# A graph network kernel: order of sums and queries in the edge loop, issue of the first loads, marks of segments, and place of the node stage's loads

**Profile.** How to read it: one execution, slowest core, us unless ns; L and a number is a source line. 1 busy time by engine, 2 the same in 40 slices (tenths; PEclk the granted TensorE clock), 3 DMA queues, 4 the chain that set the end, 5 groups by cost and what they waited for, 6 DMA issues and landing times. The chain is left out here.

```text
span 3309.4 us, 80093 instructions
## 1 busy us (share of the span) xinstructions
PE 2534.2 (77%) x11256; PEld 1925.2 (58%) x11257; DVE 2626.4 (79%) x4907; ACT 2299.1 (69%) x9425; POOL 1683.8 (51%) x1699
## 2 busy tenths in 40 slices
PE   5977777777787778788778877878873856899960
PEld 3545555555565555556556655656651646788850
DVE  5657788888888888888888888888876855788956
ACT  1238788888888888888888888888881024577740
POOL 2147777777776666666666666666630005000016
PEclk8999999999999999999999999999995568899985
DMA  7457777777777777777777676676647027111112
GB/s 166 144 172 225 223 225 233 226 227 216 222 221 219 218 211 212 206 212 211 209 203 210 200 208 199 191 202 199 196 123 102 1 50 92 55 44 45 44 29 79
DMA packets 356334, 551.94 MB, mean 167 GB/s; under 512 B 128096, under 2 KB 247262, under 8 KB 356037
## 3 DMA queue, kind: packets, MB, share of 16 engines
q0 software_dynamic: 130224, 419.32, 43.1%
q1 hardware_dynamic: 224997, 129.25, 16.1%
q10 hardware_dynamic: 816, 0.79, 0.1%
HBM read 506.24 MB, written 42.92 MB: 166 GB/s over the span
## 5 line engine op out<-in xcount | busy, mean ns | idle before, releaser
L662 POOL DMA_INDIRECT arena<-kv_tab,arena x1564 | 1534.7, 981 | 719.9 <-issue 466.0
L762 ACT ACTIVATE arena<-arena 128x64 f32 x7072 | 1740.0, 334 | 96.3 <-ACT arena L782 59.0
L802 PE MATMUL psum<-arena 128*128 (+1 forms) x3536 | 881.6, 392 | 265.2 <-DVE arena L689 218.0
L810 PE MATMUL psum<-arena 128*128 128x260 f32 x3536 | 862.3, 390 | 46.2 <-ACT arena L762 33.5
L802 PEld LDWEIGHTS psum<-arena 128*128 128x128 f32 x3536 | 638.3, 190 | 402.5 <-issue 319.4
L810 PEld LDWEIGHTS psum<-arena 128*128 128x128 f32 x3536 | 657.2, 191 | 212.9 <-issue 73.3
L689 DVE TENSOR_TENSOR arena<-arena,psum 128x1024 f32<-128x1024 f32 x442 | 539.7, 1221 | 66.0 <-POOLq L652 52.2
L693 DVE TENSOR_REDUCE arena<-arena 128x16 f32<-128x1024 f32 x442 | 536.8, 1215 | 7.6
L682 DVE TENSOR_TENSOR arena<-arena 128x512 f32<-128x512 f32 x442 | 302.1, 683 | 0.0
L749 DVE SCALAR_TENSOR_TENSOR arena<-arena,psum 128x260 f32 (+1 forms) x221 | 106.9, 484 | 244.8 <-PE psum L810 244.6
L1427 POOL DMA_INDIRECT arena<-al_tab,arena x51 | 64.4, 1262 | 414.6 <-PEq L1417 399.4
(11 more groups left out here) (221 smaller groups left out, 2159.9 us busy)
## 6 DMA issues: line engine op xcount, KB each, us to landing
arena<-dst_pad SPq DMA_DIRECT2D x442, 128.0 KB
arena<-kv_tab,arena POOLq DMA_INDIRECT x1564
kv_tab<-arena SPq DMA_DIRECT2D x51, 224.0 KB
arena<-code_tab SPq DMA_DIRECT2D x442, 2.0 KB
arena<-flag_tab SPq DMA_DIRECT2D x442, 8.0 KB
part_tab<-arena SPq DMA_DIRECT2D x442, 4.1 KB
xt_tab<-arena SPq DMA_DIRECT2D x1, 6422.8 KB, 72.3
xt_tab<-arena SPq DMA_DIRECT2D x51, 125.9 KB
```

What stands on the lines that cost most here:

```text
L662: pool.indirect_dma_start(out=kv[:, u, g, :], out_offset=None, in_=T.kv_tab[:, :], in_offset=bass.IndirectOffsetOnAxis(ap=c.source[:, e, g ...
L762: o = nc.scalar.activation(pv[:, b, g, h, 0:D], kv[:, bass.ds(buffer, 1), g, F + h * D:F + (h + 1) * D].rearrange("p a d -> p (a d)"), ACT ...
L802: o = nc.tensor.matmul(qe[h][:, g, :], hot_w[:, h, g * P:(g + 1) * P], qw, start=True, stop=True)
L810: o = nc.tensor.matmul(sums[h], hot_e[:, u % NE3, g, :], pv[:, b, g, :, :].rearrange("p h w -> p (h w)"), start=(g == 0), stop=(g == G - 1))
```

**Starting point.**

- median of 3 executions: 3332.52 us (3322.58 to 3337.17)
- profiled execution, its span: 3311.16 us, 3309.4 us
- busy share: PE, DVE, ACT, POOL: 77%, 79%, 69%, 51%
- edge loop: about 250 to 2480 us, 10.1 us a turn
- merge stage's first and last work on DVE: 2486.8, 2672.0 us
- node stage: first work on DVE, first tile's work: 2672.7, 2693.1 us
- GpSimd between two gathers of the loop: 0.30 us
- node stage: wait for a later row of h: 6.55 us
- granted TensorE clock, edge loop: 0.99 to 1.00

**Reference program.**

```
h  = relu(layernorm(x));  q, k, v = h@Wq, h@Wk, h@Wv
e  = (k[src] . q[dst]) / 16                 # per edge and head
a  = softmax of e over the edges of one dst
ft = segment_sum(v[src] * a, dst)           # per node
r  = layernorm(ft + h)*g + b
y  = layernorm(r + prelu(r@W1 + b1)@W2 + b2)*g + b
x  = x + y
h  = relu(layernorm(x));  xt = h@weight
s  = softmax over heads of leaky_relu(xt[row].attn_l + xt[col].attn_r)   # first 6250 edges only
out = x + (sum over heads of s * xt[col]), repeated for the 4 heads
```

**Change tried.** Five things. In the edge loop TensorE sums up the odd step before it makes the even queries, and SyncE loads the node numbers of a step one turn earlier, by the next turn's word (`ea_next`). In the front SyncE issues two of the five loads of X, and GpSimd the other three, the tail and the edge lists, between six shares of the clearing of q that was one memset. In the merge the marks that keep segments apart (`far`, `first`, `last`, `node`) are built on strips of 8 partitions x 221 columns ahead of the picks by matmul, added to the peaks through one more matmul, instead of on 4 x 1768 behind the picks. The node stage's weights, indices, first two rows of h and its setup on VectorE move into the merge, in SBUF at the end of the arena; the partial sums' load stands first in SyncE's list there.

```diff
@@ front stage
         @block.sync
-            for k in range(LOADS):
-                rows = T.x[k * PER * R:(k + 1) * PER * R, :].rearrange("(t p) f -> p t f", p=R)
-                for share in (slice(0, EVEN), slice(EVEN, R)):
-                    sp.dma_start(X[share, k * PER:(k + 1) * PER, :], rows[share]).then_inc(c.x_in[k], 16)
...
+            for k in range(OWN):
+                load_x(sp, k)
...
         @block.gpsimd
-            nc.gpsimd.memset(c.q[96:P, 0:NT, :], 0.0).then_inc(q_clear, 1)
-            pool.wait_ge(q_clear, 1)
...
+            clear_q(pool, 0)
+            for k in range(OWN, LOADS):
+                load_x(pool, k)
+                clear_q(pool, k - OWN + 1)
+            pool.wait_ge(tail_set, 1)
+            pool.dma_start(X[0:TAIL, NT - 1, :], T.x[(NT - 1) * R:N, :]).then_inc(c.x_in[LOADS], 16)
             pool.wait_ge(pads_set, 3)
+            for lst, tile in ((T.dst, dst_i), (T.src, src_i)):
+                pool.dma_start(tile[:, 0:NCH - 1, :], lst[0:(NCH - 1) * P * P].rearrange("(c p f) -> p c f", p=P, f=P)).then_inc(edges_in, 16)
...
@@ edge stage
         @block.sync
                 def load_nodes(h):
-                    s, u = 2 * i + h, 2 * m + h
+                    s, u = 2 * i + 2 + h, 2 * m + 2 + h
                     wait(sp, hot_w_ready, s - NN + 1)
-                    sp.dma_start(nodes[:, u % NN, :], T.dst_pad[bass.ds(ea[h] * EG, EG)].partition_broadcast(P)).then_inc(nodes_in[u % NN], 16)
+                    sp.sem_inc(load_begins, 1)
+                    sp.dma_start(nodes[:, u % NN, :], T.dst_pad[bass.ds(ea_next[h] * EG, EG)].partition_broadcast(P)).then_inc(nodes_in[u % NN], 16)
...
         @block.tensor
                     nc.tensor.transpose(shiftT, shift[:, :], c.ident[0:SC, 0:SC]).then_inc(shiftT_ready, 1)
+                if old:
+                    sum_up(2 * i - 3, 2 * m - 3, 2 * (m % 2) + 1, 1)
                 if within(i, 0, NP - 1):
                     queries(2 * i + 2, 0, even)
-                if old:
-                    sum_up(2 * i - 3, 2 * m - 3, 2 * (m % 2) + 1, 1)
                 if fresh:
                     sum_up(2 * i - 2, 2 * m - 2, 2 * b1, 0)
...
@@ merge stage
         @block.sync
+            sp.wait_ge(pads_set, 1)
+            sp.dma_start(parts[:, 0:ET - 1, :], T.part_tab[0:(ET - 1) * P, :].rearrange("(t p) f -> p t f", p=P)).then_inc(parts_in, 16)
...
+                sp.dma_start(tile, src, allow_slow_non_contiguous=True).then_inc(w_in, 16)
...
         @block.vector
+            link(nc.vector.tensor_copy(strip[:, :, :], c.codes))
+            link(nc.vector.tensor_scalar(far, first_code, float(R), P - 1.0, ALU.max, ALU.min))
+            link(nc.vector.tensor_tensor(far, far, first_code, ALU.not_equal))
+            link(nc.vector.tensor_scalar(fines[:, :, 0], far, -BIG, None, ALU.mult))
...
+            v.wait_ge(fines_summed, 1)
+            nc.vector.tensor_tensor(c.peaks.rearrange("p a e -> p (a e)"), c.peaks.rearrange("p a e -> p (a e)"), fines_ps, ALU.add).then_inc(peaks_set, 1)
...
-            link(nc.vector.tensor_scalar(far, first_code, float(R), P - 1.0, ALU.max, ALU.min))
-            link(nc.vector.tensor_tensor(far, far, first_code, ALU.not_equal))
-            link(nc.vector.scalar_tensor_tensor(first, far, -BIG, first, ALU.mult, ALU.add))
...
@@ node stage
         @block.vector
-            v.wait_ge(w_in, 16 * 10)
-            link(nc.vector.memset(eps, EPS))
...
-                    link(nc.vector.tensor_tensor(attw, wx[:, k, 0:F], att[:, d, :], ALU.mult))
```

More of the change, by code:

```diff
@@ L198, in front_phase @@
     shares = [slice(0, PER), slice(PER, NT)]
+    OWN = 2
+    SHARES = 6
+    SHARE = -(-NT // SHARES)
     LISTS_AT = 9
@@ L215, in front_phase, with clear_q @@
         block = ctx.enter_context(nc.Block())
+        def clear_q(pool, k):
+            if k == 0:
+                pool.wait_ge(iotas, 3)
+            else:
+                pool.wait_ge(q_clear, k)
+            nc.gpsimd.memset(c.q[96:P, k * SHARE:min((k + 1) * SHARE, NT), :], 0.0).then_inc(q_clear, 1)
         def clear(pool, k):
@@ L220, in clear, with load_x @@
             nc.gpsimd.memset(c.acc[:, k * PER * F:(k + 1) * PER * F], 0.0).then_inc(acc_clear, 1)
+        def load_x(eng, k):
+            rows = T.x[k * PER * R:(k + 1) * PER * R, :].rearrange("(t p) f -> p t f", p=R)
+            for share in (slice(0, EVEN), slice(EVEN, R)):
+                eng.dma_start(X[share, k * PER:(k + 1) * PER, :], rows[share]).then_inc(c.x_in[k], 16)
         @block.sync
         def _(sp):
-            for k in range(LOADS):
-                rows = T.x[k * PER * R:(k + 1) * PER * R, :].rearrange("(t p) f -> p t f", p=R)
-                for share in (slice(0, EVEN), slice(EVEN, R)):
-                    sp.dma_start(X[share, k * PER:(k + 1) * PER, :], rows[share]).then_inc(c.x_in[k], 16)
[L229 to L235, removed]
+            for k in range(OWN):
+                load_x(sp, k)
             def store_kv(t):
@@ L259, in _ @@
             pool.wait_ge(iotas, 2)
-            nc.gpsimd.memset(c.q[96:P, 0:NT, :], 0.0).then_inc(q_clear, 1)
-            pool.wait_ge(q_clear, 1)
             nc.gpsimd.iota(c.iota[:, :], pattern=[[1, P]], base=0, channel_multiplier=0,
-                           allow_small_or_imprecise_dtypes=True).then_inc(q_clear, 1)
-            pool.wait_ge(pads_set, 3)
+                           allow_small_or_imprecise_dtypes=True).then_inc(iotas, 1)
+            clear_q(pool, 0)
[4 more added lines that the diff above has]
+            pool.dma_start(X[0:TAIL, NT - 1, :], T.x[(NT - 1) * R:N, :]).then_inc(c.x_in[LOADS], 16)
+            pool.wait_ge(pads_set, 3)
+            for lst, tile in ((T.dst, dst_i), (T.src, src_i)):
+                pool.dma_start(tile[:, 0:NCH - 1, :], lst[0:(NCH - 1) * P * P].rearrange("(c p f) -> p c f", p=P, f=P)).then_inc(edges_in, 16)
+                pool.dma_start(tile[0:full_last, NCH - 1, :], lst[(NCH - 1) * P * P:full * P].rearrange("(p f) -> p f", f=P)).then_inc(edges_in, 16)
+                pool.dma_start(tile[full_last:full_last + 1, NCH - 1, 0:rest], lst[full * P:E].unsqueeze(0)).then_inc(edges_in, 16)
+            for k in range(LOADS - OWN + 1, SHARES):
+                clear_q(pool, k)
             pool.dma_start(before_i[1:P, 0:1], T.dst[0:(P - 1) * P].rearrange("(p f) -> p f", f=P)[:, P - 1:P],
@@ L553, in edge_phase @@
         kv_landed = sem("kv_landed")
+        flags_in = [sem(f"flags_in{u}") for u in range(NF)]
+        hot_w_ready, hot_e_ready, prod_ready, score_ready = sem("hot_w_ready"), sem("hot_e_ready"), sem("prod_ready"), sem("score_ready")
+        kv_in = [sem(f"kv_in{u}") for u in range(U)]
         nodes_in = [sem(f"nodes_in{u}") for u in range(NN)]
-        flags_in = [sem(f"flags_in{u}") for u in range(NF)]
-        kv_in = [sem(f"kv_in{u}") for u in range(U)]
         part_out = [sem("part_out0"), sem("part_out1")]
-        hot_w_ready, hot_e_ready, prod_ready, score_ready = sem("hot_w_ready"), sem("hot_e_ready"), sem("prod_ready"), sem("score_ready")
         ahead_ready, peak_ready, shift_ready, acc_ready = sem("ahead_ready"), sem("peak_ready"), sem("shift_ready"), sem("acc_ready")
@@ L635, in body @@
                     load_code(1)
+                if ahead_of:
+                    ea_next = groups(sp, load(sp, i + 1))
                     load_nodes(0)
@@ L641, in body @@
                     load_flags(1)
+                if ahead_of:
                     load_nodes(1)
+            first = groups(sp, load(sp, 0))
+            for h in range(2):
+                sp.dma_start(nodes[:, h, :], T.dst_pad[bass.ds(first[h] * EG, EG)].partition_broadcast(P)).then_inc(nodes_in[h], 16)
             loop(sp, NP + 4, body)
@@ L671, in _, with build_hot_w @@
         def _(v):
-            def build_hot_w(s, u, turn4, h):
-                v.wait_ge(nodes_in[u % NN], 16 * (turn4 + 1))
+            def build_hot_w(s, u, turn, h):
+                v.wait_ge(nodes_in[u % NN], 16 * (turn + 1))
                 wait(v, qe_ready, s - 1)
@@ L844, in _, with lay_out_late, keep @@
             loop(pe, LAST, body)
+def lay_out_late(T):
+    c = T.c
+    at = TOP
+    def keep(shape, dt=fp32):
+        nonlocal at
+        size = 1
+        for n in shape[1:]:
+            size *= n
+        at -= size
+        return carve(T.arena, at, shape, dt)
+    KF, KH = F // P, HID // P
+    c.w1, c.w2, c.wx = keep([P, KF, HID]), keep([P, KH, F]), keep([P, KF, F + 2 * H])
+    c.att, c.attw = keep([P, 2, F]), keep([P, F])
+    c.gain, c.shift, c.b2 = keep([R, F]), keep([R, F]), keep([R, F])
+    c.b1, c.slope, c.b1n = keep([P, KH]), keep([P, KH]), keep([P, KH])
+    c.edge_src, c.edge_dst = keep([P, NT], i32), keep([P, NT], i32)
+    c.last_dst, c.need, c.last_f = keep([1, NT], i32), keep([1, NT], i32), keep([1, NT])
+    c.hin, c.xin = keep([R, 2, F]), keep([R, 2, F])
+    c.eps = keep([R, 1])
+    c.late = at
+    assert at >= TOP - NT * F, at
 def merge_phase(nc, T):
@@ L853, in merge_phase @@
```

(112 more changed lines are left out.)

49 lines of the change are left out of this document (16 added, 33 removed).

**After the run.** Run time went up by 2.6%.

The kernel after took 3416.72 us (median of 4, 3405.26 to 3420.71) against 3329.95 us before on the same chip: a ratio of 1.0255, 95% interval 1.022 to 1.029. It is 87 us slower; 3177 us had been forecast. The profiled execution has a span of 3412.5 us.

What follows compares the result with a forecast made beforehand. The edge loop was taken as bound by a ring of engines waiting for one another, with no engine alone setting its turn. Gains of 105 + 15 + 11 + 24 = 155 us gave about 3177 us, range 3105 to 3255 us.

Steps and rivals of the forecast that it cites:

- the priced terms: Whole kernel: gains of 105 us in the edge loop, 15 front, 11 merge and 24 node stage, summing to 155 us.
- The edge loop was forecast to win 105 us: Edge loop: sums first ends VectorE's wait; at most 141 us comes back, GpSimd limits it further, so 105 us.
- The rival that was named: Edge loop: odd sums wait for ScalarE's products, delaying even queries half a microsecond a turn; 3392 us; slower had chance 0.05.
- VectorE's wait of 245 us for the odd sums: Edge loop, before L749: VectorE waits for sums TensorE runs behind the even queries; sums first gains about 1.1 us a turn.
- a ring of 9.4 us: Edge loop: score transpose, scans, exponential, 16 products and sums still form a ring of about 9.4 us a turn.
- The limit that was set by GpSimd from 300 to 600 us: Edge loop: 228 gathers at 227.6 us plus gaps of 0.30 us fill 296 of 300 us, so nothing is won there.
- Front: 15 us forecast: Front: ScalarE's third tile waits 20.8 us behind SyncE's issues; GpSimd issuing most of them saves 15 us.
- Merge: 11 us forecast: Merge: narrow marks and a matmul replace 14.5 us of marks plus a 2 us pass, costing about 5.5 us: 11 net.
- Node stage: 24 us forecast: Node stage: 13.2 us wait for weights, 5 us of setup and a later 6.6 us wait go: 24 us.
- the wait of 6.6 us for h: Node stage: a later wait for h, 6.6 us, was to go, as part of the 24 us.

Runs made afterwards that it cites:

- the first six kernels: Before (3329.95 us), after (3416.72); after with node numbers' load put back (3255.22) or shorter SyncE loop (3369.84); before with longer SyncE loop (3511.65) or sums first alone (3268.52).
- A loop of 283 instructions in three blocks: Kernel after, same load order, with SyncE's waits already covered by its even-accumulation wait and their increments left out of the loop: 3369.84 us, ratio 1.0098.

**Why the prediction was wrong.**

**The main cause.** The change is slower because SyncE's edge loop came to lie across three blocks of its code instead of two (a block is 256 of its traced instructions), so code is fetched again in each of the 35 passes, of six turns each. SyncE stands 3.6 us behind the loop's branch, and 1.8 us again ahead of the loop's eighth instruction (medians), and issues the store of a partial sum that late; VectorE waits for the landing of that store (130.7 and 91.1 us in all at its two accumulations), then TensorE and ScalarE for VectorE. With 24 idle instructions ahead of that loop and nothing else different, the changed kernel took 3251.06 us instead of 3416.72 us, and its gap was 0.22 us. With 35 such instructions the kernel before rose from 3325.78 us to 3475.16 us. A loop of 283 instructions in three blocks had the gap, one of 333 in two blocks had not. The edge stage's loss of 139 us is made up of 160 us that the place costs (2421.6 us against 2261.3 us with the loop moved) and 21 us that the rest of the change wins there, by the traces. The Trainium skill, "Runtime: NRT & Kernel Launch", Instruction fetch mechanics, says that most engines hold 512 instructions in two blocks of 256, that code is fetched ahead in sequence only, and that a taken branch to a block that is not held makes the engine wait for it. The traces agree: bounds of 256 traced instructions, fitted to the first six kernels, forecast both moved ones rightly, and the wait was 3.6 us.

**The step that failed: the priced terms were those of the work that moved.** The edge loop was forecast to win 105 us, summed from engine times and waits, and it lost 139. SyncE's code was not looked at: the earlier load of the node numbers stood for no time at all, though it made SyncE's loop 49 instructions longer and the code ahead of the loop 58 longer. With 13 taken out of the front, the loop's start moved from 410 to 455. The rival that was named, odd sums that wait for ScalarE's products, does not carry the loss: with only the order of sums and queries changed that wait did grow from 5.8 to 60.5 us in 500 us, more than the half microsecond a turn that the rival asked for, and that kernel is still faster than before (3268.52 against 3338.67 us).

**The reorder of sums and queries: right in kind, too large.** VectorE's wait of 245 us for the odd sums did go, and undisturbed turns came to 9.0 to 10 us, where a ring of 9.4 us had been worked out. But with that reorder alone the edge stage fell from 2282.7 to 2238.5 us, 44 us by the traces (70 us by the times, in one execution) where 105 us had been taken. One turn of each pass takes 11 to 14 us as a rule: in one such turn ScalarE, whose loop has 519 instructions, stands twice for nothing that the profile shows, once before its exponential (1.73 us) and once among its products (1.11 us), and TensorE falls to its lower clock behind that. Before the change this turn took about 10.6 us, the others about 10. ScalarE's sequencer, which hands out its instructions, shows there what SyncE's shows in three blocks: in every kernel, before included, it stands 3.1 to 3.5 us (median) behind its loop's branch with no semaphore to wait for, where VectorE's stands 0.23 us, though products handed out before cover most of that time. So code on its way is the likely reason here too, but ScalarE's loop was not moved, and it is not shown. With the whole change and SyncE's loop in two blocks the edge stage took 2261.3 us, 23 us more than with the reorder alone, and the slow turn 13.5 us (median) instead of 12.1; why, no run shows. The limit that was set by GpSimd from 300 to 600 us held: with the loop moved it ran 224 gathers there, before the change 228.

**Front: 15 us forecast, 3 us measured.** ScalarE's third tile was read as waiting for SyncE to issue X and the edge lists. SyncE's list did become short: the first store of h was issued at 19.46 us instead of 38.52. But ScalarE's wait hardly moved:

```profile
39.75 0.60 ACT L478 ACTIVATE arena<-arena 124x256 f32<-124x256 f32 x1 [19.82 <-DMA h_tab<-arena]
```

It had been 20.82 us. The row had named the landing of a DMA, and the DMA engines were full: from 10 to 40 us they were at least 98% busy after the change too. That fits stores that stand behind the bytes of X and the edge lists, whoever issues them; the stores were not run without those bytes. The Trainium skill, "Trainium Kernel Development and Optimization", Key Constraints, says that issuing from several engines saves only the issue time; this trace agrees.

**Merge: 11 us forecast, 1.4 us lost.** The marks built on narrow strips do bring the first scan from 41.4 to 32.9 us behind the stage's first work. But the zeros for `xt_tab` (6.4 MB) are now issued at 2644.41, behind all the weights, and flow until about 2719, into the loop that merges tiles. The timeline there:

```profile
2697.88 0.23 DVE L1121 TENSOR_SCALAR arena<-arena 128x2 f32 x1 [1.93 <-issue]
...
2700.49 0.23 DVE L1121 TENSOR_SCALAR arena<-arena 128x2 f32 x1 [1.92 <-issue]
...
2800.69 0.23 DVE L1121 TENSOR_SCALAR arena<-arena 128x2 f32 x1 [0.18 <-issue]
```

Each step reads its tile's number from SBUF into a register. Those reads took 1.87 us (median of 8 on VectorE from 2690 to 2715) and 0.30 us later, and a step about 3 us instead of 1.56. So the loop begins 72.4 us into the stage instead of 82.6, but lasts 114.3 us instead of 102.6: it gives back the 10 us that were won ahead of it, and more. That the zeros are the reason is read from the times at which they start and end; the stage was not run without them.

**Node stage: 24 us forecast, 34 us measured.** Weights, setup and first rows were there, and the first tile's work began 2 us after the stage's first work instead of 20; the wait of 6.6 us for h behind the index loads fell to 0.1 us. The term was too small by 10 us. The output stage did not change.

With the loop back in two blocks the rest of the change is worth 75 us (3325.78 to 3251.06 us), about half of the 155 us that were forecast.

**What to carry to other kernels.**

When a change touches the instructions of an engine that runs a rolled loop, even one that only issues DMAs, count its instructions and look at where the loop lies: compare the packets of the instruction queue before and after, and look for an idle stretch right behind the loop's branch that no semaphore explains. Such a loop was mended by 24 idle instructions ahead of it and spoiled by 35, so a comparison of two kernels should first make sure that both loops touch equally few blocks. And a wait that a row lays to the landing of a DMA was hardly shortened by issuing that DMA 19 us earlier while the DMA engines were full (20.82 to 19.82 us).

**What the runs showed of the hardware.**

The effect of code placement was larger than expected: 35 idle instructions, 2.1 us of work by estimate (35 at about 0.06 us from one to the next in SyncE's record), cost 149 us. An engine that does no arithmetic held up four others in two of every six turns (medians of 12.8 and 11.3 us, and 9.1 and 9.3 us with its loop moved), because its store was the last link of their ring; the third slow turn stays when SyncE's loop is moved. Each pass in three blocks brought about five more code packets of 8 KiB (171 more in 35 passes), beside some seven a pass that came also where SyncE's loop had no gap. And register reads from SBUF, 0.30 us as a rule on VectorE and TensorE, took 1.8 to 1.9 us while 6.4 MB of zeros were written.
